# Experts' hidden units in another order on the partitions: even experts on partitions 32 to 95, odd experts on 0 to 31 and 96 to 127

## The chip, the cores and the metric

The kernel runs on one core of one Trainium2 chip. The metric is the device time of one execution in microseconds (us). Of the kernel before there are three timed runs, 1690.47, 1696.76 and 1700.68 us, with the median 1696.76 us; a fourth, profiled, execution took 1697.26 us and is the one that all rows of the trace come from.

## The reference, cut to what matters

The input x has 32 images of 64 channels and 56 by 56 pixels. Two residual blocks follow each other.

```
x = x + conv_block(layernorm over channels(x))        # batch norm, sign, 3x3 convolution, relu, times a box-filtered mean
t = tokens of x                                       # 32 * 3136 tokens of 64 channels
n = layernorm(t)
logits = n @ router_w.T ; probs = softmax(logits)     # 8 experts
rw, re = top_k(probs, 2); rw = rw / rw.sum()
combine[token, expert] = rw at the two chosen experts, 0 elsewhere
out = n
for e in range(8):
    h = gelu(n @ w1[e] + b1[e])                       # 64 hidden units
    out = out + combine[:, e] * (h @ w2[e] + b2[e])
x = t + out
```

The kernel computes all eight experts for all tokens and multiplies the hidden units by the routing weight, as the sum does. Which partition holds which hidden unit doesn't matter to the sum over the units, as long as w1, b1, w2 and the routing weights agree on it.

## The kernel before, in words

Two images form a pair, with 64 channels of each on 128 partitions. There are 16 pairs, and each is cut into 7 chunks of 448 pixels (8 rows), so that there are 112 chunks. The first pass (`pass1`, the first 235 us or so) computes the batch statistics. The second pass is a software pipeline over the 112 chunks: one slot of the pipeline does for different chunks the sign and its shift (22 slots ahead), the convolution (11 ahead), the centring, the variance, the routing, and the experts of the current chunk. `steps` runs six and five pairs of slots written out at the two ends, and between them a hardware loop of five turns with 14 slots each. Each engine has its own program in a fixed order; the engines meet only in semaphores.

The experts of one chunk are four units of work m = 0 to 3, with two experts (2m and 2m+1) and both images in each. `layer1` (L759) puts the hidden units of the two experts on 128 output partitions, once for each image: 64 input rows of one image times `w1s[rows, m*128:(m+1)*128]`. Columns 0 to 63 of that slice, and with them partitions 0 to 63 of the result, belong to expert 2m, 64 to 127 to expert 2m+1. ScalarE applies the gelu with the bias `b1s[:, m]` (L919). VectorE multiplies by the routing weights in `cbc[:, b, m]` (`weigh`, L1192) and writes `hs`. `layer2` (L773) multiplies by `w2s[:, m]` and sums over partitions and m into `acc_b`.

The routing weights of a chunk lie in `stat` as 16 rows (expert and image) of 448 pixels, and must stand on all partitions of their expert. SyncE does it through memory: `put_rows` (L501) writes the 16 rows to `c_scratch` in one transfer, and `get_rows` (L513) reads them back with four transfers. Each of the four takes one contiguous piece of 1792 values (7168 bytes: two values of m, two images, 448 pixels) of the even or of the odd experts and writes it to 64 partitions. The first two, counted in `c_got[b][0]`, bring the weights for m = 0 and 1, the others, counted in `c_got[b][1]`, those for m = 2 and 3. `cbc` has two buffers b, used in turn.

SyncE issues nearly all transfers of the kernel, in one queue. Its slot is written out in `step`: `get_rows` for chunk g, `put_rows` for chunk g+1, the load of x (`load_x`, L396), the load of v (`load_v`, L403), the store of the result (`store`, L468), and `shift` (L490, four transfers of the signs). `get_rows` waits until the put of the same chunk has landed (`c_put`) and until VectorE has finished with chunk g-2 (`s_done`). `put_rows` waits for the copy of the sums (`stat_done`) and for the fetch of chunk g-1 (`c_got`). In the trace the waits of SyncE stand at L333, which is the helper `passed`.

At the start SyncE issues the first seven loads of x, then the weights and parameters (L430 to L440: 14 transfers), seven more loads of x and 12 small loads of b2. ScalarE and VectorE wait for all of these (`loaded`, `b2_loaded`) in their `prepare`.

Of the kernel before, what the change touches and what calls it, by code (L numbers as in the profile page):

```python
# [35 lines left out]
N_IMG, C, H, W = 32, 64, 56, 56  # L36
# [4 lines left out]
CH = ROWS * W  # L41
# [3 lines left out]
NE = 8  # L45
EP = NE // 2
# [35 lines left out]
GET = PUT - 1  # L82
DONE = -1
XLOAD, VLOAD = CONV + 4, SIGN + 3
BOX_SLOT = (NCH - 1 - (MAG - 1)) % NCH + 1
BOX_AHEAD = (MAG - 1 + BOX_SLOT - 1) // NCH

# [58 lines left out]
def wait(eng, sem, value):  # L146

    if not isinstance(value, int) or value > 0:
        eng.wait_ge(sem, value)
# [22 lines left out]
def parts_upto(n):  # L172

    return min(n + BPART, TOTAL - COMB + BPART) if peeled(n) else n + BPART
# [6 lines left out]
def metaformer_block(nc, x, gamma, beta_bn, conv_w, conv_b, router_w, w1, b1, w2, b2, consts, out):  # L181
# [5 lines left out]
    with ExitStack() as ctx:  # L187
        def sb(name, shape, dt=F32):
            return ctx.enter_context(nc.sbuf_tensor(name, shape, dt))

        def sem(name):
            return ctx.enter_context(nc.semaphore(name))
# [11 lines left out]
        w1s = sb("w1s", [128, NE * C])  # L204
        router = sb("router", [128, QUAD])
        w2s = sb("w2s", [128, EP, C])
        b1s = sb("b1s", [128, EP])
# [23 lines left out]
        cbc = sb("cbc", [128, 2, EP, 2, CH])  # L231
# [31 lines left out]
        z = ctx.enter_context(nc.psum_tensor("z", [128, 4, 512], F32))  # L263
# [28 lines left out]
        loaded = sem("loaded")  # L292
# [32 lines left out]
        c_got = [[sem(f"c_got{b}{q}") for q in range(2)] for b in range(2)]  # L325
        out_done = sem("out_done")
        waited = sem("waited")

        N_LOADS = 5 + 2 * (2 + 1 + 3) + 2

        def passed(eng):

            eng.sem_inc(waited, 1)  # L333
# [23 lines left out]
        def on(tau, j, n, stage):  # L357

            p, k = ahead(tau, j, n)
            if p.live():  # L360
                stage(p, k)
# [14 lines left out]
        def turn_of(p, k):  # L376

            return (p.r + k) % 2, 7 * p.h + (7 * p.r + k) // 2
# [13 lines left out]
        def _(sp):  # L392
# [23 lines left out]
            def p1_step(tau):  # L416
                nxt = tau + 1
                for j in range(NCH):
                    if nxt.live():
                        wait(sp, p_center, 7 * (tau.n - 1) + j + 1)  # L420
                        p1_load(nxt, j)
                    on(tau, j, P1_NORM, p1_store)
# [5 lines left out]
            for d in range(2):  # L428
                rows = slice(d * C, (d + 1) * C)
                sp.dma_start(cw[rows, :], conv_w.rearrange("o i a b -> o (i a b)")).then_inc(loaded, 16)  # L430
                sp.dma_start(w1s[rows, :].rearrange("k (e f) -> k e f", e=NE),
                             w1.rearrange("e k f -> k e f")).then_inc(loaded, 16)
                with nc.allow_non_contiguous_dma("a few hundred single values, once"):
                    sp.dma_start(router[rows, d * NE:(d + 1) * NE],
                                 router_w.rearrange("e k -> k e")).then_inc(loaded, 16)
                    for c, src in ((GAMMA, gamma), (BNBETA, beta_bn), (CB, conv_b)):
                        sp.dma_start(par[rows, c:c + 1], src.rearrange("(c a) -> c a", a=1)).then_inc(loaded, 16)
            sp.dma_start(w2s[:], w2.rearrange("(m e) f d -> (e f) m d", e=2)).then_inc(loaded, 16)
            with nc.allow_non_contiguous_dma("a few hundred single values, once"):
                sp.dma_start(b1s[:], b1.rearrange("(m e) f -> (e f) m", e=2)).then_inc(loaded, 16)  # L440
            p1_step(Pair(0, 0))
            for copy in range(4):
                for part in range(3):
# [48 lines left out]
            def put_rows(p, k):  # L492
                g = 7 * p.n + k
                b, nth = turn_of(p, k)
                sp.wait_ge(stat_done, g - COMB + MAG + 1)
                passed(sp)
                wait(sp, c_got[b][0], 32 * nth)
                passed(sp)
                wait(sp, c_got[b][1], 32 * nth)
                passed(sp)  # L500
                sp.dma_start(c_d[b], stat[Q_ROW * QUAD:Q_ROW * QUAD + 2 * NE, (p.r + k + COMB) % 2, :]).then_inc(c_put[b], 16)  # L501

            def get_rows(p, k):
                g = 7 * p.n + k
                b, nth = turn_of(p, k)
                sp.wait_ge(c_put[b], 16 * nth + 16)
                passed(sp)
                wait(sp, s_done, 4 * (g - 1))
                passed(sp)
                rows_of = c_d[b].rearrange("(e q r) n -> e q (r n)", e=2, q=2)  # L510
                for q in range(2):
                    for e2 in range(2):
                        sp.dma_start(cbc[e2 * C:(e2 + 1) * C, b, 2 * q:2 * q + 2, :, :].rearrange("p m i n -> p (m i n)"),  # L513
                                     rows_of[e2, q:q + 1, :].broadcast_to([C, EP * CH])).then_inc(c_got[b][q], 16)

            steps(sp, step)
            for b in range(2):
# [4 lines left out]
        def _(pe):  # L522
# [122 lines left out]
            def turn_sums(tau, j):  # L645
# [5 lines left out]
                if not filling(n):  # L651
                    wait(pe, ct_done, parts_upto(n))
                if j == BOX_SLOT and (tau + BOX_AHEAD).live():
                    pe.wait_ge(box_done, (tau + BOX_AHEAD).n + 1)
# [121 lines left out]
            def step(tau):  # L776
                for j in range(NCH):
                    e = tau.live()
                    boxing = j == BOX_SLOT and (tau + BOX_AHEAD).live()
                    on(tau, j, NORM, spread_rstd)  # L780
# [27 lines left out]
        def _(act):  # L808
# [7 lines left out]
            def prepare():  # L816
                act.wait_ge(loaded, 16 * N_LOADS)
                for d in range(2):
                    last = nc.scalar.activation(cw_sign[:, :, d, :],
                                                cw[0:C, :].rearrange("o (i t) -> o t i", t=TAPS), ACT.Sign)  # L820
                last.then_inc(signs, 1)
# [120 lines left out]
        def _(dve):  # L942
# [13 lines left out]
            def own(ins):  # L956

                n_prep[0] += 1
                ins.then_inc(prep, 1)
                dve.wait_ge(prep, n_prep[0])  # L960

            def prepare():

                dve.wait_ge(loaded, 16 * N_LOADS)
                own(nc.vector.tensor_copy(identb[:], ident[:]))
# [218 lines left out]
            def weigh(e, k, m):  # L1184

                g = 7 * e.n + k
                b, nth = turn_of(e, k)
                dve.wait_ge(h_done, 4 * g + m + 1)
                if m % 2 == 0:
                    dve.wait_ge(c_got[b][m // 2], 32 * nth + 32)  # L1190
                wait(dve, l2_done, 4 * g + m - 3)
                nc.vector.tensor_tensor(hs[:, m, :, :], z[:, 2 * (m % 2):2 * (m % 2) + 2, 0:CH], cbc[:, b, m, :, :],  # L1192
                                        ALU.mult).then_inc(s_done, 1)
# [81 lines left out]
            def step(tau):  # L1275
                for j in range(NCH):
                    def weighed(m):
                        if tau.live():
                            weigh(tau, j, m)
# [8 lines left out]

                    boxed = j == BOX_SLOT and (tau + BOX_AHEAD).live()

# [148 lines left out]
```

## Time and profile before

| | before |
|---|---|
| median of three runs | 1696.76 us |
| profiled execution | 1697.26 us |
| span from its first to its last instruction | 1695.5 us |
| mean granted TensorE clock | 0.957 |
| TensorE busy | 1551.5 us, 92% |
| VectorE busy | 1389.9 us, 82% |
| ScalarE busy | 1037.9 us, 61% |
| GpSimd busy | 671.5 us, 40% |
| SyncE's DMA queue | 364.61 MB, 85.7% of 16 engines' span |

A busy share is an average over the two passes and over the ends of the pipeline. The ends of matmuls are modelled, so a TensorE that is 92% busy is not at 92% of what it can do. The 16 DMA engines are shared by all transfers; their share is the mean over the 16. What is worth reading is which wait ends last in a slot of the second pass, and the chain of work that ended last.

### The profile page before, as it was taken

How to read it: one execution, taken by the hardware profiler on the slowest of the kernel's cores; microseconds unless marked ns; L12 is line 12 of the kernel's file. 1: busy time of each engine (PE TensorE's matmuls, PEld its weight loads, DVE VectorE, ACT ScalarE, POOL GpSimd, SP SyncE). 2: the span in 40 equal slices, each digit the busy share in tenths (PEclk: the TensorE clock that was granted, in tenths of full speed). 3: DMA queues.
4: the chain of work that ended last, by engine and by line, in shares of the span. 5: the costliest groups of instructions: out<-in, count | busy, mean ns of one | idle time of the engine just before them, and what ended most of it. 6: DMA issues, size and time to landing. Idle time of an engine off the chain costs nothing.

```text
span 1695.5 us, 41229 instructions
## 1 busy us (share of the span) xinstructions
PE 1551.5 (92%) x9461; PEld 599.0 (35%) x9461; DVE 1389.9 (82%) x4535; ACT 1037.9 (61%) x1663; POOL 671.5 (40%) x2180
## 2 busy tenths in 40 slices
PE   6999948689999999899989998999899999999877
PEld 2333313233343333333333333333333333333322
DVE  3888851789998999798979897989799989898874
ACT  4666626567675766576756665666566666555443
POOL 2444411644444444344434443434344444444300
PEclk8999956889999999999999999999999999999998
DMA  5888745489999999899989999999999999987887
GB/s 162 250 259 256 244 137 165 115 199 231 238 233 232 243 233 232 211 226 235 239 208 223 241 229 219 231 231 234 217 236 236 237 232 224 214 202 183 185 188 169
DMA packets 161164, 367.84 MB, mean 217 GB/s; under 512 B 29328, under 2 KB 132096, under 8 KB 160928
## 3 DMA queue, kind: packets, MB, share of 16 engines
q1 hardware_dynamic: 159904, 364.61, 85.7%
q8 instruction: 84, 1.38, 0.4%
q14 instruction: 152, 1.25, 0.3%
q10 hardware_dynamic: 1024, 0.61, 0.1%
HBM read 283.92 MB, written 54.59 MB: 200 GB/s over the span
## 4 chain that ended last, share of the span: by engine, by line
DMA 49%; SPq 16%; issue 12%; PE 10%; POOL 6%; DVE 4%; ACT 1%; POOLq 1%; DVEq 0%; ACTq 0%
DMA c_scratch<-stat 48%; SPq L513 13%; PE z L759 2%; PE bank L773 2%; POOL rtz L1346 1%; POOL rtz L1347 1%; POOL rtz L1345 1%; PE z L525 1%; POOL prt L1348 1%; PE bank L686 1%; PE z L560 1%; DMA cbc<-c_scratch 1%; DVE hs L1192 1%; PE bank L532 1%; SPq L490 1%
## 5 line engine op out<-in xcount | busy, mean ns | idle before, releaser
L1192 DVE TENSOR_TENSOR hs<-z,cbc 128x896 f32<-128x896 f32 x448 | 466.9, 1083 | 62.2 <-DMA cbc<-c_scratch 39.1
L919 ACT ACTIVATE z<-z,b1s 128x896 f32<-128x896 f32 x448 | 423.3, 978 | 149.3 <-PE z L759 148.7
L759 PE MATMUL z<-u,w1s 64*128 64x448 f32 x1792 | 417.5, 582 | 25.4 <-DVE hs L1192 25.2
L773 PE MATMUL bank<-hs,w2s 128*64 128x448 f32 x1792 | 408.7, 556 | 0.1
L759 PEld LDWEIGHTS z<-u,w1s 64*128 64x128 f32 x1792 | 155.5, 190 | 226.8 <-issue 116.1
L1384 POOL COPY cs<-cs 112x192 bf16<-112x192 bf16 x112 | 38.9, 347 | 389.2 <-DVE cs L1272 389.2
L899 ACT ACTIVATE stat<-bank 128x448 f32<-128x448 f32 x109 | 59.2, 543 | 202.5 <-PE bank L525 202.5
L773 PEld LDWEIGHTS bank<-hs,w2s 128*64 128x64 f32 x1792 | 112.4, 136 | 155.1 <-issue 128.7
L1345 POOL TENSOR_TENSOR rtz<-rt 112x8 f32<-112x8 f32 x336 | 66.8, 199 | 242.6 <-DVE rt L1173 225.1
L686 PE MATMUL bank<-xs,cw_pass 128*64 128x448 bf16 x1344 | 150.9, 360 | 0.0
L1392 POOL TENSOR_TENSOR x1t<-yr,xin 128x448 f32<-128x448 f32 x112 | 127.0, 1134 | 50.8 <-POOL rt L1348 34.7
L1398 POOL TENSOR_TENSOR x1t<-x1t,u 128x448 f32<-128x448 f32 x112 | 127.7, 1140 | 2.9 <-DVE u L1182 2.8
L884 ACT ACTIVATE xc<-bank 128x448 f32<-128x448 f32 x102 | 55.4, 543 | 119.8 <-PE bank L723 119.8
L686 PEld LDWEIGHTS bank<-xs,cw_pass 128*64 128x64 bf16 x1344 | 79.2, 112 | 91.8 <-issue 54.5
L540 PE MATMUL bank<-ct,spread 128*64 128x448 bf16 x448 | 86.9, 384 | 24.9 <-issue 24.2
L1347 POOL TENSOR_TENSOR rtz<-rtz,c 112x8 f32<-112x8 f32 (+2 forms) x432 | 91.5, 212 | 33.8
L1346 POOL TENSOR_TENSOR rtz<-rtz,nvar 112x8 f32<-112x8 f32 (+2 forms) x432 | 91.2, 211 | 33.9
L830 ACT ACTIVATE x1t<-z 128x448 f32<-128x448 f32 x112 | 60.8, 543 | 71.0 <-PE z L560 61.6
L876 ACT ACTIVATE yr<-bank,par 128x448 f32<-128x448 f32 x112 | 81.1, 724 | 37.9 <-PE bank L686 37.6
L525 PE MATMUL bank<-u,router 128*32 128x448 f32 x214 | 100.5, 551 | 0.0
L525 PE MATMUL bank<-sq,img_mean 128*32 128x448 f32 x206 | 96.7, 551 | 0.0
L1248 DVE TENSOR_TENSOR key<-key,rank 112x64 f32<-112x64 f32 x112 | 77.4, 691 | 23.1 <-issue 23.1
(147 smaller groups left out, 2625.8 us busy)
## 6 DMA issues: line engine op xcount, KB each, us to landing
cbc<-c_scratch SPq DMA_DIRECT2D x448, 448.0 KB, 7.5
xin<-in_x_dram SPq DMA_DIRECT2D x168, 224.0 KB, 7.9
xs<-sg SPq DMA_DIRECT2D x448, 58.0 KB, 6.6
v_scratch<-x1t SPq DMA_DIRECT2D x112, 224.0 KB, 2.7
vt<-v_scratch SPq DMA_DIRECT2D x112, 224.0 KB, 8.5
out_dram<-ob SPq DMA_DIRECT2D x112, 224.0 KB, 8.6
xs<-in_x_dram SPq DMA_DIRECT2D x56, 224.0 KB, 3.3
c_scratch<-stat SPq DMA_DIRECT2D x112, 28.0 KB, 8.7
```

The lines of the kernel that those rows point to most:

```text
L513: sp.dma_start(cbc[e2 * C:(e2 + 1) * C, b, 2 * q:2 * q + 2, :, :].rearrange("p m i n -> p (m i n)"), rows_of[e2, q:q + 1, :].broadcast_to( ...
L525: return pe.matmul(dst[quad * QUAD:(quad + 1) * QUAD, :CH], weights[:, :], src, start=True, stop=True, tile_position=(0, quad * QUAD))
L540: mm = pe.matmul(dst[i * C:(i + 1) * C, :CH], spread[:, o:o + C], rows, start=True, stop=True)
L686: mm = pe.matmul(y_b[i * C:(i + 1) * C, :CH].rearrange("p (r c) -> p r c", c=W), cw_pass[:, i, t, :], xs[:, p.r, i, ROWS * k + dy:ROWS * k ...
L759: pe.matmul(bank[2 * (m % 2) + i][:, :CH], w1s[rows, m * 128:(m + 1) * 128], u[rows, k, :], start=True, stop=True).then_inc(z_ps, 1)
L773: mm = pe.matmul(rows[i], w2s[:, m, :], hs[:, m, i, :], start=False, stop=(m == EP - 1))
L919: nc.scalar.activation(hidden, hidden, ACT.Gelu, bias=b1s[:, m:m + 1]).then_inc(h_done, 1)
L1192: nc.vector.tensor_tensor(hs[:, m, :, :], z[:, 2 * (m % 2):2 * (m % 2) + 2, 0:CH], cbc[:, b, m, :, :], ALU.mult).then_inc(s_done, 1)
L1346: own_step(4 * n + 2, nc.gpsimd.tensor_tensor(z, z, nv, ALU.mult))
L1347: own_step(4 * n + 3, nc.gpsimd.tensor_tensor(z, z, c, ALU.add))
L1392: nc.gpsimd.tensor_tensor(x1t[:, p.r, at(k)], yr[:, (p.r + k) % 2, :], xin[:, at(k)], ALU.add).then_inc(x1_done, 1)
L1398: nc.gpsimd.tensor_tensor(x1t[:, p.r, at(k)], x1t[:, p.r, at(k)], u[:, k, :], ALU.add).then_inc(t1_done, 1)
```

## The change

A table `HIDDEN` gives three ranges of partitions, each with the parity of its experts and the first hidden unit on it: 32 to 95 hold the 64 units of the even expert, 0 to 31 the units 0 to 31 of the odd expert, 96 to 127 its units 32 to 63. The loads of `w1s` (columns of each slice), `w2s` and `b1s` (partitions) follow the table, each in three transfers instead of one. The fetch of the routing weights follows it too: one transfer to 64 partitions and two to 32 partitions in place of two to 64, so six for a chunk instead of four. The semaphore counts follow (48 for 32, and 27 loads for 19). Nothing changes on the other engines but the values they wait for.

```
+HIDDEN = ((32, 96, 0, 0), (0, 32, 1, 0), (96, 128, 1, 32))

-        N_LOADS = 5 + 2 * (2 + 1 + 3) + 2
+        N_LOADS = 5 + 2 * (1 + 3 + 1 + 3) + 6

-                sp.dma_start(w1s[rows, :].rearrange("k (e f) -> k e f", e=NE),
-                             w1.rearrange("e k f -> k e f")).then_inc(loaded, 16)
+                for a, z, odd, f in HIDDEN:
+                    sp.dma_start(w1s[rows, :].rearrange("k (m p) -> k m p", m=EP)[:, :, a:z],
+                                 w1.rearrange("(m e) k f -> e k m f", e=2)[odd, :, :, f:f + z - a]).then_inc(loaded, 16)
...
-            sp.dma_start(w2s[:], w2.rearrange("(m e) f d -> (e f) m d", e=2)).then_inc(loaded, 16)
-            with nc.allow_non_contiguous_dma("a few hundred single values, once"):
-                sp.dma_start(b1s[:], b1.rearrange("(m e) f -> (e f) m", e=2)).then_inc(loaded, 16)
+            for a, z, odd, f in HIDDEN:
+                sp.dma_start(w2s[a:z, :, :],
+                             w2.rearrange("(m e) f d -> e f m d", e=2)[odd, f:f + z - a, :, :]).then_inc(loaded, 16)
+                with nc.allow_non_contiguous_dma("a few hundred single values, once"):
+                    sp.dma_start(b1s[a:z, :],
+                                 b1.rearrange("(m e) f -> e f m", e=2)[odd, f:f + z - a, :]).then_inc(loaded, 16)

-                wait(sp, c_got[b][0], 32 * nth)
+                wait(sp, c_got[b][0], 48 * nth)

                 for q in range(2):
-                    for e2 in range(2):
-                        sp.dma_start(cbc[e2 * C:(e2 + 1) * C, b, 2 * q:2 * q + 2, :, :].rearrange("p m i n -> p (m i n)"),
-                                     rows_of[e2, q:q + 1, :].broadcast_to([C, EP * CH])).then_inc(c_got[b][q], 16)
+                    for a, z, odd, _ in HIDDEN:
+                        sp.dma_start(cbc[a:z, b, 2 * q:2 * q + 2, :, :].rearrange("p m i n -> p (m i n)"),
+                                     rows_of[odd, q:q + 1, :].broadcast_to([z - a, EP * CH])).then_inc(c_got[b][q], 16)

-                    dve.wait_ge(c_got[b][m // 2], 32 * nth + 32)
+                    dve.wait_ge(c_got[b][m // 2], 48 * nth + 48)
```

SyncE's queue in one slot, just behind the hardware loop, before (partitions x values per partition; in brackets the semaphores that it waits for):

```order
L513 DMA cbc<-c_scratch 64x1792 [waits c_put1,s_done]
L513 DMA cbc<-c_scratch 64x1792 x3
L501 DMA c_scratch<-stat 16x448 [waits stat_done,c_got00,c_got01]
L396 DMA xin<-in_x_dram 128x448 [waits x1_done]
L403 DMA vt<-v_scratch 128x448 [waits sums_ps]
L468 DMA out_dram<-ob 128x448 [waits out_done,stored1]
L490 DMA xs<-sg 64x464 [waits s_sign,y_ps,shifted0]
L490 DMA xs<-sg 64x464 x3
```

The same slot of SyncE's queue now:

```order
L518 DMA cbc<-c_scratch 64x1792 [waits c_put1,s_done]
L518 DMA cbc<-c_scratch 32x1792 x2
L518 DMA cbc<-c_scratch 64x1792
L518 DMA cbc<-c_scratch 32x1792 x2
L506 DMA c_scratch<-stat 16x448 [waits stat_done,c_got00,c_got01]
L397 DMA xin<-in_x_dram 128x448 [waits x1_done]
L404 DMA vt<-v_scratch 128x448 [waits sums_ps]
L473 DMA out_dram<-ob 128x448 [waits out_done,stored1]
L495 DMA xs<-sg 64x464 [waits s_sign,y_ps,shifted0]
L495 DMA xs<-sg 64x464 x3
```

Two transfers were added ahead of the put and of all that stands behind it in the slot; the waits stand where they stood.

SyncE's queue at the program's start, from the parameters to the loads of b2, before:

```order
L437 DMA par<-in_L_conv_b_dram 64x1
L438 DMA w2s<-in_L_ffn_w_dram 128x4x64
L440 DMA b1s<-in_L_ffn_b_dram 128x4x1
L407 DMA xs<-in_x_dram 128x448 x7
L445 DMA b2f<-in_L_ffn_b_dram 8x64 x12
```

The same place now:

```order
L439 DMA par<-in_L_conv_b_dram 64x1
L441 DMA w2s<-in_L_ffn_w_dram 64x4x64
L444 DMA b1s<-in_L_ffn_b_dram 64x4x1
L441 DMA w2s<-in_L_ffn_w_dram 32x4x64
L444 DMA b1s<-in_L_ffn_b_dram 32x4x1
L441 DMA w2s<-in_L_ffn_w_dram 32x4x64
L444 DMA b1s<-in_L_ffn_b_dram 32x4x1
L408 DMA xs<-in_x_dram 128x448 x7
L450 DMA b2f<-in_L_ffn_b_dram 8x64 x12
```

Four transfers were added here, and four more above this place (two for each of the two loads of `w1s`), all ahead of the second seven loads of x and of the loads of b2.

## Rows read from the trace of the kernel before

**Rows 1.** The page: chain that ended last, shares of the span.

```profile
DMA 49%; SPq 16%; issue 12%; PE 10%; POOL 6%; DVE 4%; ACT 1%; POOLq 1%; DVEq 0%; ACTq 0%
```

**Rows 2.** SyncE's waits, whole span: waited for, us in total, times, longest.

```profile
SPq L333 <- DMA c_scratch<-stat: 455.0, 106, 8.7
```

**Rows 3.** SyncE's timeline, two slots: start us, us, what.

```profile
1002.38 0.34 SPq L501 DMA_DIRECT2D c_scratch<-stat  x1
...
1010.80 2.39 SPq L513 DMA_DIRECT2D cbc<-c_scratch  x4
1013.60 0.34 SPq L501 DMA_DIRECT2D c_scratch<-stat  x1
...
1016.17 2.42 SPq L490 DMA_DIRECT2D xs<-sg  x4
1022.13 2.39 SPq L513 DMA_DIRECT2D cbc<-c_scratch  x4
```

**Rows 4.** Transfers by line: kind, count, KB each, median us from issue to landing.

```profile
cbc<-c_scratch SPq DMA_DIRECT2D x448, 448.0 KB, 7.5
xin<-in_x_dram SPq DMA_DIRECT2D x168, 224.0 KB, 7.9
xs<-sg SPq DMA_DIRECT2D x448, 58.0 KB, 6.6
```

**Rows 5.** Busy time by stretch; last three columns: PE clock, DMA share, GB/s.

```profile
40.00:240.00 200.00, 176.53 (x747) 63.59 (x745) 165.67 (x473) 121.92 (x256) 85.75 (x358) 0.95 0.75 241
1014.00:1019.00 5.00, 5.00 (x36) 2.06 (x32) 4.53 (x18) 3.92 (x5) 1.76 (x4) 1.00 1.00 215
1020.00:1022.30 2.30, 2.30 (x22) 1.07 (x22) 2.16 (x14) 2.30 (x5) 0.99 (x5) 1.00 0.96 292
```

**Rows 6.** The transfer to c_scratch: us to landing, min, median, max.

```profile
DMA to landing us min/median/max: 1.6/8.7/11.0
```

**Rows 7.** VectorE's waits for the fetch: whole span, 500 to 1350, 1350 to 1695 us.

```profile
DVE hs L1192 <- DMA cbc<-c_scratch: 39.1, 32, 4.2
DVE hs L1192 <- DMA cbc<-c_scratch: 11.0, 15, 1.2
DVE hs L1192 <- DMA cbc<-c_scratch: 28.2, 17, 4.2
```

**Rows 8.** Chain of work 980 to 1030 us, TensorE's part: start us, us, what.

```profile
1001.65 1.70 PE z L759 x8
...
1013.19 0.31 PE bank L540 x2
1013.50 1.70 PE z L759 x8
...
1023.99 0.55 PE bank L525 x3
```

**Rows 9.** Timeline of all engines in three late slots.

```profile
1006.39 2.09 DVE L1192 TENSOR_TENSOR hs<-z,cbc 128x896 f32<-128x896 f32 x2 [0.37 <-DMA cbc<-c_scratch]
...
1622.00 2.37 SPq L513 DMA_DIRECT2D cbc<-c_scratch  x4
...
1629.13 2.09 DVE L1192 TENSOR_TENSOR hs<-z,cbc 128x896 f32<-128x896 f32 x2 [2.72 <-DMA cbc<-c_scratch]
...
1633.19 2.37 SPq L513 DMA_DIRECT2D cbc<-c_scratch  x4
...
1639.98 2.09 DVE L1192 TENSOR_TENSOR hs<-z,cbc 128x896 f32<-128x896 f32 x2 [1.68 <-DMA cbc<-c_scratch]
...
1644.73 3.36 SPq L513 DMA_DIRECT2D cbc<-c_scratch  x4
```

**Rows 10.** SyncE's timeline at the start, and two pieces of the chain there.

```profile
8.99 0.62 SPq L431 DMA_DIRECT2D w1s<-in_L_ffn_w_dram  x1
9.66 0.98 SPq L434 DMA_DIRECT2D router<-in_L_ffn_router_w_dram  x1
...
12.68 0.59 SPq L438 DMA_DIRECT2D w2s<-in_L_ffn_w_dram  x1
13.31 0.51 SPq L440 DMA_DIRECT2D b1s<-in_L_ffn_b_dram  x1
13.92 3.29 SPq L407 DMA_DIRECT2D xs<-in_x_dram  x7
...
21.07 3.03 DMA b2f<-in_L_ffn_b_dram
26.56 0.77 DVE par L977
```

More of the change, by code:

```diff
@@ L496, in put_rows @@
                 passed(sp)
-                wait(sp, c_got[b][0], 32 * nth)
+                wait(sp, c_got[b][0], 48 * nth)
                 passed(sp)
-                wait(sp, c_got[b][1], 32 * nth)
+                wait(sp, c_got[b][1], 48 * nth)
                 passed(sp)
```

## The prediction

> **What bounds the kernel now.** I read first the chain that ended last, then SyncE's own waits, its timeline over two slots, the busy time by stretch, and last VectorE's waits and the late slots.
>
> In the chain, 49% of the span is time of transfers and 16% is issuing by SyncE, while TensorE, busy for 92% of the span, holds only 10% [rows 1]. The transfer is the small one to `c_scratch`: SyncE waited for it 106 times and 455.0 us in all, 4.3 us a time [rows 2]. The timeline shows the ring: the put is issued at 1002.38, the four fetches begin at 1010.80 as soon as it has landed, the next put follows at 1013.60, and the next fetches begin at 1022.13 [rows 3]. So the ring is 2.80 us (four issues and the way to the put) and 8.53 us until the put has landed, 11.33 us, and no other engine takes part in it.
>
> Why does a put of 28 KB take 8.5 us? In an empty queue one took 1.6 us, the median is 8.7 [rows 6]. It stands behind the four fetches, and these are 4 x 448 KB = 1835 kB [rows 4]. In a stretch where nearly nothing but fetches moves, the DMA engines are busy for 1.00 of the time and move 215 GB/s; in the stretch behind it, with the loads, the store and the shifts, it is 292 GB/s at 0.96, or 304 GB/s when busy; in the first pass, where whole 128-partition tiles move, 241 at 0.75, or 321 [rows 5]. So the fetch runs at two thirds of the rate of other transfers. By these rates a slot has 1835/215 = 8.5 us of fetch, and three tiles of 224 KB, four of 58 KB and the put, together 954 kB, at 304 GB/s 3.1 us [rows 4, 5]: 11.7 us of work for the DMA engines.
>
> TensorE stands beside it. From 1013.50 to 1024.54 its pieces follow each other without a hole; with the L540 piece of 0.31 us, which that slot still owes, this is 11.35 us for a slot [rows 8]. The slot before was longer, 11.85 us from 1001.65 to 1013.50, and in it VectorE waited 0.37 us for the fetch [rows 8, 9]. So DMA ring and TensorE are nearly level in the body, 11.3 to 11.7 against 11.35. At the end, with the convolution, the centring and the norm gone from the slots, the ring stays at 11.2 and 11.5 us (fetches at 1622.00, 1633.19 and 1644.73), and VectorE waits 2.72 and 1.68 us in these slots [rows 9]. What the DMA side costs directly is VectorE's wait for the fetch: 39.1 us in all, 11.0 between 500 and 1350 us in 15 waits, and 28.2 behind 1350 us in 17 [rows 7].
>
> **The change, part by part.**
>
> The rate of the fetch. Before, one transfer writes partitions 0 to 63, the next 64 to 127. Now half of the bytes (917 kB) goes to 32 to 95, the other half in pieces to 0 to 31 and to 96 to 127. No row shows a transfer to 32 to 95. The bounds are the present rate, 215 GB/s, so no gain, and the quickest stretch beside it, 304 to 321 GB/s [rows 5]. I take 321 for this half, because the reason that I see for the low rate is that a 64-partition destination in one half of the memory reaches only part of the way in, while the tiles with all 128 partitions don't suffer: 917/321 = 2.9 us for 4.3. For the odd half, whose pieces each still lie in one half of the memory, I take the present 215 GB/s, 4.3 us. Bounds for it: it could be quicker, since engines that are out of step write to different halves (2.9), or slower by the smaller pieces (I allow 0.5 us). The fetch becomes 7.2 us for 8.5, a gain of 1.4 us a slot (0 to 2.8).
>
> For the mechanism the Trainium skill has a rule. "SBUF — State Buffer", section "Door 1: The DMA port swizzle", says that bit 6 of the partition and bits 4 to 2 pick one of 16 ports, so that 0 to 63 covers only eight, with an asymptote near 218 GB/s; the 215 GB/s of rows 5 agrees with it. By its formula 32 to 95 covers all 16. The same page's section "Can I just issue two DMAs to hit both halves?" says the contrary for this case, that only a transfer over all 128 partitions reaches all 16 ports; that is the first rival below.
>
> The two added issues. Four fetches are issued in 2.39 us and four shifts in 2.42, 0.60 us each with the gaps; the put to 16 rows takes 0.34 [rows 3]. No row has an issue to 32 partitions; it lies between 0.34 and 0.60, and I take 0.6, so that the put is issued 1.2 us later. It hides behind the fetches that are still queued: the put could not land before they are done. In the ring the put lands 1.4 us sooner after the first fetch, not 1.2 later. The cover is gone only if the queue is empty when the put arrives; then 2.8 + 1.2 us of issue and 1.6 us of landing make 5.6 us, far from deciding. SyncE's slot from the fetch to the end of the shifts, 1010.80 to 1018.59 [rows 3], grows from 7.8 to 9.0 us and fits into 11.35. Loads, store and shifts come 1.2 us later; they were issued several slots ahead or, as the store, have one slot of slack.
>
> The body. The DMA work of a slot goes from 11.7 to 10.3 us, one us below TensorE's 11.35. The fetch then gains on its user in every slot, and the 11.0 us of waits go. Each such wait also costs TensorE a little more than itself: 0.50 us more than 11.35 at a wait of 0.37 [rows 8, 9], 0.13 for each of 15, another 2 us. What is late next is TensorE, as in the slots without a wait, and it isn't changed.
>
> The end. The ring of 11.2 to 11.5 us becomes 9.8 to 10.1 with a gain of 1.4, and 8.4 to 8.7 with 2.8. The slot's own work is its length less its wait: 11.19 - 2.72 = 8.5 and 11.54 - 1.68 = 9.9, mean 9.2 [rows 9]. So of the mean wait of 2.2 us there remain 0.6 to 0.9 with the small gain and none with the large; the 28.2 us [rows 7] shrink by 60 to 100%. I take 80%, 22.6 us.
>
> The start. Eight more transfers are issued ahead of the loads of x and b2: four of `w1s`, two of `w2s`, two of `b1s`. From issue to issue these take 0.67 (8.99 to 9.66), 0.63 and 0.61 us [rows 10]: 4 x 0.67 + 2 x 0.63 + 2 x 0.61 = 5.2 us. All of it lies on the chain: b2 lands at 24.10, VectorE's preparation follows at once (26.56 is part of it), and the first pass goes on from there [rows 10]. If 32-partition issues cost 0.34, it is 3.4. I take 5.2 us, a loss.
>
> Sum: -11.0 - 2 - 22.6 + 5.2 = -30.4 us. From the profiled execution, 1697.26 us (a span of 1695.5 and 1.8 around it), this gives 1667 us. That execution lies 0.5 us above the median of the runs, so it stands for that too.
>
> **The rivals.**
>
> *The rate stays.* What limits the fetch is not where it is written but how it is read (64 copies of one 7168-byte piece), or the rule of the whole 128 partitions holds. For it: all fetches have both properties, and the rows can't part them. Against it: 215 GB/s is near half of what the DMA engines could do at the other stretches' rate only if something is halved, and a transfer to half of the memory is the plain half. Then the waits of 39.1 us stay and the start costs 5.2: 1702 us. Chance 0.12. By the page's sentence quoted above the time would be this one.
>
> *SyncE's issuing decides (slower).* Place: the ring's 2.8 us from fetch to put. If the landing of the put after its issue stays at 8.5 us (its time is not the queue ahead of it), the ring becomes 12.5 us, above TensorE's 11.35. Price: about 1.2 us on each of some 100 slots, less what slack gives back, 60 to 110 us: about 1780. It decides once the put's landing stays above 11.35 - 4.0 = 7.4 us. Against it: 1.6 us in an empty queue and the fetch's 8.5 us of work ahead [rows 4 to 6]. Chance 0.03.
>
> *Half of the gain.* The even half gets quicker, but the two 32-partition pieces get slower, or other transfers shift the loss: a ring gain of about 0.7 us. Then half of 33.6 + 2 us: 1697.3 - 17.8 + 5.2 = 1685 us. Chance 0.17.
>
> *More than forecast.* Both halves gain, 2.8 us a slot. All waits go (39.1), 4 us follow with them, and the start costs 3.4: 1697.3 - 43.1 + 3.4 = 1658; with the ring no longer in the way of any slot down to about 1645. Chance 0.20.
>
> **How the numbers follow.** The forecast, 1667 us with its own range 1660 to 1677, has 0.48. A difference below 0.5% (8.5 us) can't be told from none with this kernel. Faster by more than that, under 1688.3: 0.48 + 0.20 + 0.11 of the half gain = 0.79. Within: 0.06 of the half gain and 0.06 of the rate that stays = 0.12. Slower, over 1705.2: 0.06 of the rate that stays (the range of its start and added issues) and 0.03 = 0.09. The range leaves out the tail below and most of the two rivals above: 1645 to 1691 us.
>
> **What would show it.** In the changed kernel's trace: in stretches of pure fetches the GB/s rises from 215 to about 255 (1835 kB in 7.2 us); if not, the rate stays. VectorE's wait for the fetch falls from 39.1 us to under 8. SyncE's wait for the put falls from 455 us, and its median landing from 8.7 to about 6. The put follows the first fetch after about 4.0 us, not 2.8. In the body the slot is 11.35 us where it was 11.85; at the end it is 9.3 to 9.8. b2's landing moves from 24.10 to about 29.3. The forecast is wrong if the GB/s in the fetch's stretches doesn't move, or if it moves and the slots stay as long because something else than the ring held them.

## The result, and the profile after

Four runs of the changed kernel gave 1635.78 to 1644.34 us, median 1638.82 us, against a median of 1694.82 us for the kernel before in its four timed runs; the ratio is 0.967, with a 95% interval of 0.963 to 0.971. The forecast was 1667 us with a range of 1645 to 1691. The way was right, the gain of 56 us is nearly twice the 30 us forecast, and the median lies 6 us below the range. The profiled execution took 1644.34 us with a span of 1642.5 us, 53.0 us less than the span before. (It is the longest of the four runs, the median is 5.5 us shorter.)

The chain that ended last, from the page of the changed kernel (shares of the span by engine):

```profile
PE 68%; issue 11%; DVE 8%; POOL 6%; DMA 3%; SPq 3%; ACT 1%; POOLq 1%; DVEq 0%; ACTq 0%
```

It was 49% transfers and 16% issuing of SyncE with 10% TensorE [rows 1]. Now TensorE holds it. SyncE's own waits in the changed kernel (us in total, times, longest):

```profile
SPq L334 <- DVE ob L1206: 144.5, 104, 5.9
SPq L334 <- DMA c_scratch<-stat: 115.7, 66, 5.7
SPq L334 <- DVE hs L1197: 83.2, 78, 4.0
```

The 455.0 us for the put [rows 2] are down to 115.7, and in their place SyncE waits for VectorE: the ring of put and fetch no longer runs at its own pace, the engines set it. VectorE's wait for the fetch, 39.1 us before [rows 7], in the changed kernel:

```profile
DVE hs L1197 <- DMA cbc<-c_scratch: 3.4, 1, 3.4
```

The transfer to `c_scratch` lands, in the changed kernel, after (min, median, max)

```profile
DMA to landing us min/median/max: 1.5/6.5/8.2
```

where the median was 8.7 [rows 6]. The rate stands in the busy time by stretch (last three columns: granted TensorE clock, DMA share, GB/s), first two stretches of nearly pure fetches, then 300 us of the body, after:

```profile
1588.00:1593.00 5.00, 4.91 (x33) 1.77 (x31) 4.76 (x13) 2.65 (x4) 0.00 (x0) 1.00 1.01 251
1597.00:1602.00 5.00, 4.73 (x33) 1.74 (x30) 4.76 (x13) 2.91 (x5) 0.00 (x0) 1.00 0.93 300
1000.00:1300.00 300.00, 288.55 (x1897) 114.31 (x1895) 268.35 (x896) 195.22 (x301) 130.02 (x400) 0.98 0.83 235
```

and the same 300 us in the kernel before:

```profile
1000.00:1300.00 300.00, 284.64 (x1841) 111.60 (x1839) 260.80 (x866) 189.85 (x292) 126.22 (x390) 0.97 0.94 229
```

The fetch ran at 215 GB/s [rows 5], and these two stretches have 251 and 300; 255 had been forecast. A stretch of 5 us holds more of the even or more of the odd experts' pieces by where it is cut, so one stretch doesn't give the rate. The landings do. In the traces the pieces of a fetch land, in us after the first of them was issued (medians of the chunks 15 to 94, counted from 0; e is a piece of the even, o of the odd experts):

| kernel | landings of the pieces |
|---|---|
| before | e 4.57, o 6.89, e 9.07, o 11.51 |
| changed | e 4.05, o 5.12, o 6.18, e 7.58, o 8.62, o 10.35 |
| split_only | e 4.72, o 5.86, o 6.93, e 9.00, o 10.13, o 11.68 |
| src_rows | e 4.90, o 6.99, e 9.10, o 11.53 |

The second even piece, 459 kB, lands 1.4 us behind the piece ahead of it, where it took 2.2 us before: about 325 GB/s for 210. The two odd pieces together, 459 kB too, still take 2.1 us. So the even half alone got quicker. The ring by itself is seen at the end of the program, in SyncE's timeline of the changed kernel (start us, us, what):

```profile
1585.24 3.21 SPq L518 DMA_DIRECT2D cbc<-c_scratch  x6
1588.71 0.42 SPq L506 DMA_DIRECT2D c_scratch<-stat  x1
...
1595.52 3.21 SPq L518 DMA_DIRECT2D cbc<-c_scratch  x6
```

10.28 us, of which 3.47 to the put and 6.81 until it has landed and the next fetch starts; it was 11.19 [rows 9]. In the six late slots of the changed kernel in which the fetch starts right behind the landing of the put, this ring is 9.5 to 10.5 us, on average 10.0.

**Where the 53 us come from.** VectorE writes 112 results (`ob`, L1201 before, L1206 after), one for each slot. From the starts of these in the traces the second pass is cut into stretches: 12 slots while it fills, 66 slots of the body, the 4 slots in which the hardware loop turns back, and the last 16 + 13 slots. All in us; the last column is the first result's start. The rows below the second belong to the experiments.

| kernel | fill, 12 | body, 66 | turns, 4 | next 16 | last 13 | first result |
|---|---|---|---|---|---|---|
| before | 136.8 | 783.2 | 73.7 | 187.3 | 142.4 | 368.9 |
| changed | 135.8 | 765.3 | 63.0 | 180.4 | 121.3 | 373.6 |
| after_again | 135.8 | 764.4 | 55.6 | 180.3 | 122.1 | 372.6 |
| split_only | 135.8 | 782.2 | 71.1 | 189.2 | 141.5 | 373.0 |
| src_rows | 137.6 | 794.1 | 69.5 | 189.4 | 146.5 | 366.0 |
| half_bytes | 135.8 | 766.0 | 58.9 | 180.3 | 115.2 | 368.5 |
| one_wide | 136.0 | 765.4 | 51.8 | 180.3 | 115.2 | 367.7 |
| woven | 136.0 | 766.6 | 57.4 | 180.4 | 115.2 | 372.9 |
| woven_late | 135.7 | 765.2 | 56.1 | 180.3 | 114.9 | 362.2 |
| traffic | 136.0 | 766.6 | 60.2 | 180.4 | 115.2 | 366.9 |
| traffic2 | 139.3 | 897.3 | 69.7 | 202.1 | 119.3 | 368.2 |

Two of these stretches as the trace shows them. The last 15 results (first and last start of the group), before:

```profile
L1201 DVE TENSOR_TENSOR ob<-bank,x1t x15: 615/615/625, 1538.4 to 1692.3; 128x448 f32<-128x448 f32 x15
```

and in the changed kernel:

```profile
L1206 DVE TENSOR_TENSOR ob<-bank,x1t x15: 611/615/625, 1506.9 to 1639.4; 128x448 f32<-128x448 f32 x15
```

Fourteen slots in 153.9 us before and in 132.5 now. So the sum is: start +4.7, fill -1.0, body -17.9, turns -10.7, end (6.9 + 21.1) -28.0: -52.9 us.

### The profile page after: what moved, and what is told of

It is laid out like the page before. It is cut to its first block, busy times and chain, and to the rows that moved or that the text cites. A ratio compares the mean times of both kernels' runs of the same rounds, so it can differ in the third digit from the quotient of the medians.

```text
span 1642.5 us, 41461 instructions
## 1 busy us (share of the span) xinstructions
PE 1530.0 (93%) x9461; PEld 595.4 (36%) x9461; DVE 1388.4 (85%) x4535; ACT 1036.0 (63%) x1663; POOL 675.0 (41%) x2180
## 3 DMA queue, kind: packets, MB, share of 16 engines
q8 instruction: 84, 1.38, 0.3%
q14 instruction: 153, 1.25, 0.3%
q10 hardware_dynamic: 1024, 0.61, 0.1%
## 4 chain that ended last, share of the span: by engine, by line
PE 68%; issue 11%; DVE 8%; POOL 6%; DMA 3%; SPq 3%; ACT 1%; POOLq 1%; DVEq 0%; ACTq 0%
PE z L764 20%; PE bank L778 18%; PE bank L691 7%; PE bank L530 5%; PE bank L728 5%; PE bank L545 4%; PE bank L537 3%; DMA c_scratch<-stat 2%; PE bank L775 2%; DVE hs L1197 2%; PE z L530 1%; POOL rtz L1351 1%; POOL rtz L1352 1%; PE bank L747 1%; POOL rtz L1350 1%
## 5 line engine op out<-in xcount | busy, mean ns | idle before, releaser
L764 PE MATMUL z<-u,w1s 64*128 64x448 f32 x1792 | 406.0, 571 | 5.2 <-DVE hs L1197 5.1
L1389 POOL COPY cs<-cs 112x192 bf16<-112x192 bf16 x112 | 39.1, 349 | 391.2 <-DVE cs L1277 391.2
L728 PE MATMUL bank<-x1t,center 128*64 128x448 f32 x408 | 94.8, 543 | 0.4 <-issue 0.4
```

Source lines behind the costliest of these rows:

```text
L728: mm = pe.matmul(c2_bank(n)[rows, :CH], center[:, rows], x1t[:, p.r, at(k)], start=True, stop=True)
L764: pe.matmul(bank[2 * (m % 2) + i][:, :CH], w1s[rows, m * 128:(m + 1) * 128], u[rows, k, :], start=True, stop=True).then_inc(z_ps, 1)
```

## The experiments

### Is it the place on the partitions? (split_only)

```
-HIDDEN = ((32, 96, 0, 0), (0, 32, 1, 0), (96, 128, 1, 32))
+HIDDEN = ((0, 64, 0, 0), (64, 96, 1, 0), (96, 128, 1, 32))
```

> The changed kernel with the table (0 to 63 even, 64 to 95 and 96 to 127 odd): six transfers of the same sizes and the same eight extra loads at the start, but the partitions of the kernel before. Theory A (what counts is that a transfer reaches both halves of the memory, and half of the fetch now does): no gain is left, only the start's 5 us, so 1697 to 1704 us, fetch stretches near 215 GB/s, VectorE waits about 39 us for the fetch. Theory B (the smaller pieces themselves, or engines out of step, bring the gain): 1639 to 1655 us.

Measured: 1697.33 us, ratio to before 1.0003 (0.998 to 1.002). The whole gain is gone with the partitions alone, while transfers, sizes and the loads at the start are those of the changed kernel. VectorE's wait and the body's rate in this run:

```profile
DVE hs L1197 <- DMA cbc<-c_scratch: 39.1, 30, 5.3
```
```profile
1000.00:1300.00 300.00, 285.13 (x1854) 112.29 (x1848) 261.33 (x872) 191.87 (x294) 125.74 (x386) 0.97 0.95 228
```

Both are the numbers of the kernel before, and so is the landing of the second even piece, 2.1 us behind the one ahead of it for 1.4 in the changed kernel. The run also shows what the two added issues cost. SyncE waited 381.0 us for the put instead of 455.0, and the second pass took 1319.9 us from the first to the last result against 1323.4: the 1.2 us are taken out of a wait. Theory A holds and B, that smaller pieces bring the gain, falls.

### Is it the reading of one row 64 times? (src_rows)

```
-    rows_of[e2, q:q + 1, :].broadcast_to([C, EP * CH])
+    v_d[2 * q + e2, 0:C, 0:EP * CH]
```

> The kernel before, but each of the four fetches reads 64 different rows of 7168 bytes (from v_scratch) instead of 64 copies of one row; the routing weights are replaced by other numbers. Destinations, sizes and counts are as before. Theory A (the destination limits): same time as before within 0.5%, 1688 to 1702 us, 215 GB/s in the fetch stretches. Theory C (reading one piece 64 times limits): the rate rises to 300 GB/s or more and the time falls to 1640 or below.

Measured: 1708.01 us, ratio 1.008 (1.005 to 1.011). VectorE's wait for the fetch:

```profile
DVE hs L1192 <- DMA cbc<-v_scratch: 49.2, 43, 5.1
```

64 different rows are no quicker than 64 copies: the second and third piece land 2.1 us after the one ahead of them, where the kernel before has 2.3 and 2.2. The kernel is a little slower, 11 us above the kernel before (1696.69 us, the median of its 14 runs beside these) and outside theory A's half per cent. Repeating a row is not what holds the fetch at 215 GB/s, so the first rival's first cause falls too. Why different rows cost these 11 us was not followed further.

### How much is there to win? (one_wide, half_bytes)

```
-                    for e2 in range(2):
-                        sp.dma_start(cbc[e2 * C:(e2 + 1) * C, b, 2 * q:2 * q + 2, :, :].rearrange("p m i n -> p (m i n)"),
-                                     rows_of[e2, q:q + 1, :].broadcast_to([C, EP * CH])).then_inc(c_got[b][q], 16)
+                    sp.dma_start(cbc[:, b, 2 * q:2 * q + 2, :, :].rearrange("p m i n -> p (m i n)"),
+                                 rows_of[0, q:q + 1, :].broadcast_to([128, EP * CH])).then_inc(c_got[b][q], 16)
```

> The kernel before, but the weights for two values of m come in one transfer to all 128 partitions, 896 KB, all from the row of the even experts (the odd experts get the even experts' weights): two transfers for a chunk instead of four, same bytes. Theory A: all of the fetch runs at the rate of whole tiles, 300 to 350 GB/s, the ring falls to 8.5 us, the second pass runs on TensorE alone; no extra loads at the start: 5 us under the changed kernel plus a little of the end, 1625 to 1636 us. Theory C (the source limits): 215 GB/s and 1690 us.

Measured: 1624.67 us, ratio 0.959 (0.956 to 0.962), at the lower edge of theory A's 1625 to 1636. As many bytes go to the same places as before, but each transfer reaches all 128 partitions. Busy time by stretch, a late one of nearly pure fetches and one of the body:

```profile
1577.00:1581.00 4.00, 4.00 (x22) 1.35 (x20) 3.79 (x11) 1.90 (x3) 0.35 (x1) 1.00 1.00 376
...
1000.00:1300.00 300.00, 292.82 (x1957) 117.25 (x1959) 275.06 (x923) 201.60 (x309) 131.50 (x406) 1.00 0.68 243
```

The fetch runs at 376 GB/s, 1.75 times the 215 of the kernel before [rows 5]. Over the body, 243 GB/s at a share of 0.68 is 357 while busy, where the kernel before had 229 at 0.94, 244. Its two issues, from SyncE's timeline (start us, us, what):

```profile
1576.05 0.80 SPq L512 DMA_DIRECT2D cbc<-c_scratch  x2
1577.10 0.32 SPq L501 DMA_DIRECT2D c_scratch<-stat  x1
```

They take 0.80 us together, where four took 2.39 [rows 3]. The last 15 results:

```profile
L1200 DVE TENSOR_TENSOR ob<-bank,x1t x15: 612/616/625, 1490.0 to 1616.4; 128x448 f32<-128x448 f32 x15
```

14 slots in 126.4 us.

```
-                        sp.dma_start(cbc[e2 * C:(e2 + 1) * C, b, 2 * q:2 * q + 2, :, :].rearrange("p m i n -> p (m i n)"),
-                                     rows_of[e2, q:q + 1, :].broadcast_to([C, EP * CH])).then_inc(c_got[b][q], 16)
+                        sp.dma_start(cbc[e2 * C:(e2 + 1) * C, b, 2 * q, :, :].rearrange("p i n -> p (i n)"),
+                                     rows_of[e2, q:q + 1, 0:2 * CH].broadcast_to([C, 2 * CH])).then_inc(c_got[b][q], 16)
...
+            nc.gpsimd.memset(cbc[:, :, :, :, :].rearrange("p b m i n -> p (b m i n)"), 1.0).then_inc(cleared, 1)
```

> The kernel before, but each of the four fetches brings only 896 of the 1792 values (the other half of cbc stays at a constant written once): four transfers to the same 64 partitions, half the bytes. It shows the floor of the other engines when the fetch costs 4.3 us of the DMA engines instead of 8.5. If what the changed kernel won is only a shorter fetch, this wins as much without the start's 5 us: 1625 to 1636 us, and the four turns of the hardware loop (17.9, 18.9, 17.6, 19.3 us between results before, 13.8, 16.4, 18.2, 14.6 in the changed kernel) are shorter too if code comes in faster beside less traffic, 12 to 16 us; if these four slots were shorter by chance, they are 17 to 19 us here.

Measured: 1628.22 us, ratio 0.960 (0.957 to 0.962), inside the expected 1625 to 1636. It reaches the same stretches as one_wide within 0.6 us: 766.0 in the body, 180.3 and 115.2 at the end. A fetch half as large at the old rate and a whole one at the rate of all partitions end at one floor, that of TensorE and VectorE. The changed kernel is on this floor in the body and in the 16 slots behind it, and 6 us above it in the last 13; these 6 us lie in its last three slots (8.9, 10.0 and 6.4 us for 7.2, 7.2 and 4.7 in the two runs), where the engines need less than the ring.

### The start, and a better kernel (woven, woven_late)

`woven` lays the units of the two experts in turn on the partitions, 2f + e, so that one transfer to 128 partitions can bring both experts' weights.

```
+                    sp.dma_start(cbc[:, b, 2 * q:2 * q + 2, :, :].rearrange("p m i n -> p (m i n)"),
+                                 rows_of[:, q, :].unsqueeze(0).broadcast_to([C, 2, EP * CH])).then_inc(c_got[b][q], 16)
...
+                for m in range(EP):
+                    nc.gpsimd.tensor_copy(w1s[:, m * 128:(m + 1) * 128].rearrange("k (f e) -> k f e", e=2),
+                                          w1_f[:, m * 128:(m + 1) * 128].rearrange("k (e f) -> k f e", e=2)).then_inc(woven, 1)
```

> The kernel before, with the units of the two experts in turn on the partitions (partition 2f + e holds unit f of expert e). Then one transfer of 896 KB brings both experts' weights for two values of m to all 128 partitions: its source repeats the pair of rows 64 times. Two fetch transfers for a chunk instead of four (before) or six (changed). w1s is put in this order by four copies of GpSimd in the first pass; w2s and b1s come in eight transfers instead of two, six more at the start. Theory A (what counts is the reach over the partitions): the fetch runs at 340 GB/s as in the run with the even row alone (1624.7 us), and the start costs 3 to 4 us: 1626 to 1632 us. Rival (a source that repeats two rows in turn costs something, or splits over fewer DMA engines): fetch rate under 250 GB/s and 1640 us or more.

Measured: 1630.86 us, ratio 0.963 (0.960 to 0.966), inside theory A's 1626 to 1632. Its body in the trace:

```profile
1000.00:1300.00 300.00, 290.39 (x1925) 115.41 (x1919) 272.49 (x911) 198.75 (x306) 131.72 (x404) 0.99 0.70 240
```

240 at 0.70, 343 GB/s while busy: near one_wide's 357, so the repeated pair of rows costs little, and VectorE has no wait for the fetch left.

> The same, and all loads that only the second pass needs (w1, w2, b1, router, gamma, beta: 16 transfers) are issued behind those of b2 and of four chunks of the third pair, where SyncE otherwise stands idle from 23.7 to 37 us; GpSimd reorders w1s between the passes. Theory (each transfer ahead of b2 costs its 0.6 us of issue on the chain): against the kernel before 10 transfers and against woven 16 are gone from ahead of b2's loads, 10 us under woven, 1616 to 1622 us. Rival (something else than these issues holds the start, as the loads of constants or VectorE's preparation): within 3 us of woven.

```
             p1_step(Pair(0, 0))
             ...                                  # the 12 loads of b2
+            p1_step(Pair(0, 1), 4)
+            ...                                  # w1, router, gamma, beta, w2, b1: then_inc(late, 16)
+            p1_step(Pair(0, 1), NCH, 4)
```

Measured: 1621.55 us, ratio 0.958 (0.956 to 0.961), inside the expected 1616 to 1622 and the fastest kernel of this study that computes the reference, 17 us below the changed one. Against woven the first result comes 10.7 us earlier, for 16 transfers taken from ahead of b2's loads: 0.67 us each. The issue of a transfer on the chain at the start costs what SyncE's timeline shows for it. In the changed kernel the same place shows (start us, us, what)

```profile
4.76 2.49 SPq L433 DMA_DIRECT2D w1s<-in_L_ffn_w_dram  x3
...
10.54 1.94 SPq L433 DMA_DIRECT2D w1s<-in_L_ffn_w_dram  x3
...
17.63 0.43 SPq L441 DMA_DIRECT2D w2s<-in_L_ffn_w_dram  x1
18.11 0.43 SPq L444 DMA_DIRECT2D b1s<-in_L_ffn_b_dram  x1
18.64 3.21 SPq L408 DMA_DIRECT2D xs<-in_x_dram  x7
```

The second seven loads of x begin at 18.64 instead of 13.92 [rows 10], 4.7 us later, and b2 lands at 29.12 for 24.10.

### The turns of the hardware loop (traffic, traffic2, after_again)

Four times, in the kernel before near 677, 850, 1024 and 1197 us, all engines pause where the loop turns back; the waits have no releaser in the trace ("issue"). Over the whole span, before:

```profile
POOL cs L1379 <- issue: 30.6, 4, 7.9
PE bank L540 <- issue: 24.2, 5, 6.2
DVE key L1248 <- issue: 23.1, 4, 5.9
```

and in the changed kernel:

```profile
PE bank L545 <- issue: 16.2, 5, 4.7
DVE key L1253 <- issue: 12.7, 4, 4.0
...
POOL cs L1384 <- issue: 8.9, 4, 2.6
```

The prediction has no term for these 10.7 us. Two causes were set against each other: the load on the DMA engines, over which code comes in too (the page of the kernel before lists two instruction queues, with 1.38 and 1.25 MB), and the slack of the ring. `traffic` is one_wide with one more transfer of 448 KB in every slot:

```
+            def more(p, k):
+                g = 7 * p.n + k
+                wait(sp, more_in, 16 * g)
+                passed(sp)
+                sp.dma_start(spare[:, :], v_d[2, 0:C, 0:EP * CH]).then_inc(more_in, 16)
```

> The run with one 128-partition fetch from the even row (1624.7 us, no wait for the fetch, DMA share 0.68 to 0.70, the four turns of the hardware loop 12.9, 13.1, 12.9 and 12.9 us), plus one more transfer of 448 KB to 64 unused partitions in every slot, of which nothing waits but the next of its kind. It brings 2.1 us of DMA work a slot; SyncE's ring is not bound by it. Theory T (at a turn the engines stand still until code has come in over the same DMA engines, so the turn is longer the busier these are): turns of 14 to 18 us and the other slots unchanged at 765 us for 66. Rival (turns got shorter because the ring of put and fetch had slack): turns stay at 13 us.

Measured: 1628.40 us, ratio 0.962 (0.959 to 0.965), with a DMA share of 0.85 to 0.86 in the body and turns of 15.0, 16.1, 14.2 and 14.9 us, 60.2 together. That is inside theory T's 14 to 18 us each, but woven, with no more load than one_wide, has 57.4.

> The run traffic, but with two extra transfers of 448 KB a slot (to the lower and to the upper 64 partitions of the unused tile), so that the DMA share comes near the 0.95 of the kernel before, while the fetch itself stays at one 128-partition transfer of the even row for two values of m. Theory T (the turns of the hardware loop wait for code that comes in beside the other transfers): four turns of 68 to 74 us together, as before (73.7), not the 51.8 and 60.2 us of one_wide and traffic. Rival (it was the slack of the put and fetch ring): 52 to 60 us, as long as VectorE hardly waits for the fetch.

Measured: 1800.77 us, ratio 1.063 (1.061 to 1.066). The expectation's condition failed: VectorE waited for the fetch again.

```profile
DVE hs L1201 <- DMA cbc<-c_scratch: 157.3, 69, 5.8
```
```profile
400.00:700.00 300.00, 273.47 (x1766) 106.28 (x1761) 245.22 (x822) 185.50 (x282) 120.25 (x370) 0.98 0.95 283
```

The turns are 69.7 us, but with full DMA engines the ring is full too, so this run doesn't part the causes. It shows something else. The sum by which the kernel before was read gives for this run 1835/376 = 4.9 us of fetch, 3.1 of the rest and 2 x 459/215 = 4.3 of the extra transfers, 12.3 us; the body's slot is 897.3/66 = 13.6 us. Once the DMA work of a slot passes the 11.6 us of the other engines, the slot follows it, and by a little more than the sum says.

> The changed kernel once more, for a second trace. If the turns of the hardware loop follow the load of the DMA engines and not chance, they sum to 58 to 66 us again (63.0 in the first trace; the kernel before had 73.7); the other 66 slots stay at 765 us within 1.5, the last 13 slots at 121 us within 2.

Measured: 1641.80 us, ratio 0.970 (0.968 to 0.971). Body and end repeat within 1 us (764.4, 180.3, 122.1). The turns are 55.6 us, just under the expected 58 to 66 and 7.4 less than in the first trace.

So far the turns: 69.5 to 73.7 us in the four runs with a DMA share of 0.92 or more, 51.8 to 63.0 in the seven at 0.86 or less. Within the second group there is no order by load (58.9 at a share of 0.60, 57.4 and 51.8 at 0.70, 60.2 at 0.86), and one kernel varies by 7 us.

What goes with the differences in the second group is TensorE's granted clock. Three turns, in the kernel before, the changed kernel and one_wide (first engine column: TensorE busy; third column from the end: granted clock):

```profile
1192.30:1211.60 19.30, 13.37 (x75) 5.02 (x71) 10.33 (x37) 7.72 (x12) 5.21 (x16) 0.82 0.82 203
```
```profile
671.80:685.50 13.70, 10.90 (x75) 4.22 (x71) 10.13 (x36) 7.60 (x12) 5.24 (x16) 1.00 0.76 209
```
```profile
1157.20:1170.10 12.90, 10.51 (x73) 4.21 (x71) 10.27 (x36) 7.65 (x12) 5.21 (x16) 1.00 0.63 222
```

In each of the four turns of the kernel before, TensorE stands still (5.9 us in the one shown), and from about the end of that pause its clock is granted at the lower level, 1.2 GHz, for 6.8 us. In the changed kernel these stretches are 0, 3.4, 6.8 and 3.4 us long, in one_wide there is none. The matmuls of such a slot, 75 or so in each, take 10.5 us in one_wide and up to 13.6 us with 6.8 us at the lower clock. Split into TensorE busy and not busy, the four turns are 51.5 + 22.2 us before, 48.7 + 14.2 in the changed kernel, 44.5 + 11.1 in after_again and 42.2 + 9.6 in one_wide. Half_bytes, one_wide, woven, woven_late and traffic have 9.6 to 10.6 us not busy, and nearly all their difference is in the busy part, 42.2 to 50.0. The four runs with a DMA share of 0.92 or more have 18.4 to 22.2 us not busy.

So among the less loaded runs the turns differ mainly by what the clock does behind the pause, and the time in which TensorE stands still is about twice as long where the DMA engines are saturated. Whether the code's way in or the lack of slack in the ring lengthens it is open.

## Why the prediction was wrong in size

**The bound.** Right. The chain's reading (the ring of put and fetch, level with TensorE) is borne out by half_bytes and one_wide: with less time for the fetch, and all else nearly as before, they gain 68 and 72 us on 1696.69 us.

**The rate of the fetch.** Right. Forecast were 2.9 us for the even half and an unchanged 4.3 for the odd one; by the landings it is 2 x 1.4 = 2.8 us and 2 x 2.1 = 4.2. The gain comes from the place on the partitions (split_only), and not from how the source is read (src_rows). The ring at the end is 10.0 us on average; forecast were 9.8 to 10.1. The Trainium skill, "SBUF — State Buffer", section "Door 1: The DMA port swizzle", picks the port by bits 6 and 4 to 2 of the partition; by it 32 to 95 reaches all 16 ports. The runs agree in that the place decides (1.4 against 2.1 us for an even piece, 1639 against 1697 us); the ports themselves no run shows. The sentence of its section "Can I just issue two DMAs to hit both halves?" that only a transfer over all 128 partitions reaches all of them would have left the 64-partition piece as slow as it was, and that is not what was measured. This was the second cause of the first rival, at 0.12, with 1702 us; split_only, which has the partitions of before, took 1697.

**The two added issues.** Right in that they cost nothing: split_only has them, and its second pass is 3 us shorter than before. The put follows the first fetch after 3.47 us where the prediction said 4.0, as a 32-partition issue is somewhat shorter than 0.60 (at the start the two loads to 64 partitions take 0.66 and 0.61 us to issue, the four to 32 partitions 0.61, 0.43, 0.43 and 0.43).

**The start.** Forecast +5.2 us, measured +4.7. (The 3.4 us for issues of 0.34 do not come out of that figure: 8 x 0.34 is 2.7.)

**What failed: TensorE's own time was taken as fixed, and the turns were left out.** The prediction said of TensorE that "it isn't changed", and priced the waits alone. The traces split each stretch into TensorE busy and not busy, and show how long its clock was granted at the lower of its two levels (1.2 for 2.4 GHz). All in us, for the kernel before, the changed one and one_wide:

| stretch | busy | not busy | at the lower clock |
|---|---|---|---|
| fill, 12 | 136.6, 135.6, 135.7 | 0.2, 0.2, 0.3 | 0, 0, 0 |
| body, 66 | 763.1, 753.8, 754.6 | 20.1, 11.5, 10.9 | 10.2, 0, 0 |
| turns, 4 | 51.5, 48.7, 42.2 | 22.2, 14.2, 9.6 | 27.3, 13.7, 0 |
| last 29 | 301.6, 294.6, 292.6 | 28.1, 7.1, 2.9 | 13.7, 3.4, 0 |

From the first to the last result the second pass got 57.7 us shorter. 37.6 of these are time in which TensorE stood still, and 20.1 are its own busy time, for the same matmuls. An estimate from the last column: at half the clock a stretch loses at most half of its length, and (51.2 - 17.1)/2 = 17 us. So most of the 20.1 us goes with the clock: in the kernel before it fell behind waits of TensorE in the body, at the turns and at the end, and of the three kernels the one with the fewest waits has no such stretch. No run changed the clock by itself, and the ends of matmuls are modelled; the rest of the 20.1 us is open.

**The body: mis-sized.** The step was "-11.0 - 2": VectorE's waits for the fetch between 500 and 1350 us, and 0.13 us more for each. Measured -17.9 us over 66 slots, to the floor that half_bytes and one_wide share: 8.6 us of standing still, for the 13 forecast, and 9.3 of busy time. The signs gave another figure than the sum, 11.35 us a slot for 11.85, which would be 33 us; measured are 11.60 for 11.87. The right reading was within reach. Behind the last turn of the kernel before, VectorE waits for the fetch only once, for 0.5 us, and the 13 slots there take 151.0 us, 11.6 each (result starts from 1211.6 to 1362.6). 66 of these are 767 us for the 783.2 that the body took.

**The end: mis-sized.** The step was 80% of 28.2 us. Measured -28.0 us, 6.9 in the 16 slots behind the loop and 21.1 in the last 13: 21.0 of standing still, near the 22.6 forecast, and 7.0 of busy time. The engines' own floor there is 180.3 and 115.2 us, so 34 us were to be had, more than the waits shown. The estimate of a slot's own work, 9.2 us from two slots, was too high for the last ones (115.2/13 = 8.9).

**The turns: at nothing in the sum.** -10.7 us in the first trace, -18.1 in the second. Of the 10.7 some 8 are standing still and 3 busy time.

In sum the missing 22.5 us of the span are the turns (10.7), the end (5.4), the body (4.9), the fill (1.0) and the start (0.5). The rival "more than forecast" came nearest, 1645 to 1658 us for 1639, but by another cause: it wanted the odd half quicker too, and that half was not. Of the signs, VectorE's wait for the fetch was to fall under 8 us: it is 3.4 in the first trace and 11.8 in that of after_again.

## What to carry to other kernels

A transfer to 64 partitions is worth its place: here 32 to 95 ran about 1.5 times as fast as 0 to 63 (1.4 us for 2.1), and one transfer to all 128 at 1.75 times (376 GB/s for 215). Where a row is repeated for two groups of partitions, put the groups in turn on the partitions and fetch both with one transfer. When a ring of transfers is level with the engines, don't price its shortening by the waits that are shown at its end: take the floor from a whole run of slots in which next to nothing was waited for, multiply by the slots, and look in the trace for stretches in which TensorE's clock is low behind a wait, as some of these come back too. A transfer at the start costs its 0.6 us of issue if a later one is waited for, so issue first what is waited for first.

## What the runs showed of the hardware

- Two issues of 128-partition transfers of 896 KB took 0.80 us together (one_wide, late slots), six of 64 and 32 partitions 3.21 us: the larger transfers are not only faster but also cheaper to issue.
- Copies of one row, or of two rows in turn, are no slow source. One_wide reads copies of one row and woven copies of two, and over the DMA engines' busy time in the body they have 357 and 343 GB/s, where the kernel before has 244. With 64 different rows of the same size the kernel before took 11 us longer.
- The pauses at the turns of a hardware loop differ between runs of one kernel (63.0 and 55.6 us for four). TensorE stands still there for 9.6 to 14.2 us in four turns at a DMA share of up to 0.86, and for 18.4 to 22.2 us at 0.92 or more. Behind a pause its clock was granted at 1.2 GHz for 0 to 10.2 us, and the matmuls of that slot, 10.5 us at 2.4 GHz, took up to 13.6.
